# 8-wide-head attention: the ones column packed with the values, the maxima half a step further ahead, and a third pair of stacks

## The edit

The value tile has 32 columns for each head, of which 8 hold values. Now one of the free columns holds ones, so that `weighted` gives the sum of the exponentials beside the values; to make room, its heads go to two column blocks of the products' bank, and `sums` is gone. The products are copied to SBUF by ScalarE, turned by two TensorE transposes (`turn_products`), divided on VectorE with queries on the partitions (a reciprocal of 16 columns and two products of 64), turned back by a third transpose (`turn_mixed`) and copied by ScalarE to `ot` (`by_channel`). The first half of the scores and maxima is now made one sequence earlier than before, and the order of the work within a step is changed on TensorE, VectorE and ScalarE. There are three pairs of stacks instead of two. The rows of `wo` are reordered on the host to fit. The setup no longer makes the tile of ones, fills the ones columns, and fills the third pair of stacks on VectorE.

```diff
@@ setup
+                for t in range(QUAD):
+                    at = SUM_AT[t]
+                    nc.gpsimd.memset(m.v_pad[p][:].rearrange("k b (c t) w -> k (b c) t w", t=QUAD)[:, :, t, at:at + 1], 1.0)
...
+            nc.vector.memset(m.k_stack[2][:], 0.0)
+            nc.vector.memset(m.q_stack[2][:], 1.0)
@@ attention8, sync
-            for u in range(2):
+            for u in range(STACKS):
                 masks(u)
...
-                if u > 1:
-                    sp.wait_ge(s.t_mm, 2 * G * (u - 1))
+                if u >= STACKS:
+                    sp.wait_ge(s.t_mm, 2 * G * (u - STACKS + 1))
                     masks(u)
@@ scalar
+            def products(n):
+                act.wait_ge(s.o_mm, n + 1)
+                if n > 1:
+                    act.wait_ge(s.o_turned, n - 1)
+                nc.scalar.copy(o_sb[n % 2][:], o_ps[:, 0:2 * T].rearrange("p (c t) -> p c t", t=T)).then_inc(s.o_sb, 1)
+
+            def by_channel(n):
+                g, b = n // G, n % G
+                act.wait_ge(s.mixed_turned, n + 1)
+                if b == 0 and g > 1:
+                    act.wait_ge(s.out_mm, g - 1)
+                nc.scalar.copy(ot[g % 2][:, T * b:T * (b + 1)], o_ps[:, 2 * T:3 * T]).then_inc(s.ot, 1)
...
             for n in range(NB):
                 k, g, b = n + AHEAD, n // G, n % G
-                if k < NB:
-                    norm(k)
                 exps(n, 0)
+                if n > 0:
+                    products(n - 1)
+                if n > 2:
+                    by_channel(n - 3)
+                if not rotate and g + 2 < NG and b == 1:
+                    evacuate(g + 2, 0)
+                exps(n, 1)
                 if k < NB:
                     modulate(k)
                 if not rotate and g + 2 < NG and b == 1:
-                    evacuate(g + 2, 0)
                     evacuate(g + 2, 1)
-                exps(n, 1)
+                if k + 1 < NB:
+                    norm(k + 1)
@@ vector
             def divide(n):
-                g, b = n // G, n % G
-                dve.wait_ge(s.o_mm, n + 1)
+
+                dve.wait_ge(s.o_turned, n + 1)
+                turned = tr_ps[:, 2 * T:4 * T]
+                sums = bass.AP(turned.tensor, turned.offset + SUM_AT[0],
+                               [list(turned.ap[0]), [T + SUM_AT[2] - SUM_AT[0], 2], [32, NQ], [1, 2]])
+                nc.vector.reciprocal(recip[:].rearrange("p (b c a) -> p b c a", b=2, c=NQ), sums).then_inc(s.recip, 1)
+                dve.wait_ge(s.recip, n + 1)
                 if n > 0:
-                    dve.wait_ge(s.o_free, n)
-                nc.vector.reciprocal(recip[:], o_ps[:, T:2 * T]).then_inc(s.recip, 1)
-                dve.wait_ge(s.recip, n + 1)
-                if b == 0 and g > 1:
-                    dve.wait_ge(s.out_mm, g - 1)
-                nc.vector.tensor_tensor(ot[g % 2][:, T * b:T * (b + 1)], o_ps[:, 0:T], recip[:],
-                                        ALU.mult).then_inc(s.o_free, 1)
+                    dve.wait_ge(s.mixed_turned, n)
+                for b in range(2):
+                    values_in = turned[:, T * b:T * (b + 1)].rearrange("p (c w) -> p c w", w=32)[:, :, 16 * b:16 * (b + 1)]
+                    scale = recip[:, DH * b:DH * (b + 1)].rearrange("p (c a) -> p c a", a=2)
+                    nc.vector.tensor_tensor(
+                        mixed[:, 64 * b:64 * (b + 1)].rearrange("p (c a d) -> p c a d", c=NQ, a=2),
+                        values_in.rearrange("p c (a d) -> p c a d", a=2),
+                        scale.unsqueeze(3).to_broadcast([128, NQ, 2, DH]), ALU.mult).then_inc(s.mixed, 1)
...
+            tops(1, 0)
             for n in range(NB):
                 g, b = n // G, n % G
+                if n + 1 < NB:
+                    tops(n + 1, 1)
+                between(g, b, 1)
+                if n + 1 < NB:
+                    top_by_head(n + 1)
                 if n > 1:
                     divide(n - 2)
-                if n + 1 < NB:
-                    tops(n + 1, 0)
+                if n + 2 < NB:
+                    tops(n + 2, 0)
                 between(g, b, 0)
-                if n + 1 < NB:
-                    tops(n + 1, 1)
-                    top_by_head(n + 1)
-                between(g, b, 1)
@@ tensor
                 for t in range(QUAD):
                     for c in range(NQ):
-                        h = QUAD * c + t
-                        nc.tensor.matmul(o_ps[32 * c:32 * c + 32, 0:T], v_pad[n // G % 3][:, n % G, h, :],
-                                         probs[n % 2][:, T * h:T * (h + 1)], start=t == 0, stop=t == QUAD - 1)
...
+                        h, block_at = QUAD * c + t, T * (t // 2)
+                        last = nc.tensor.matmul(o_ps[32 * c:32 * c + 32, block_at:block_at + T], v_pad[n // G % 3][:, n % G, h, :],
+                                                probs[n % 2][:, T * h:T * (h + 1)], start=t % 2 == 0, stop=t % 2 == 1)
+                last.then_inc(s.o_mm, 1)
+
+            def turn_products(n):
+                pe.wait_ge(s.ht, min(n + 2 + AHEAD, NB))
+                pe.wait_ge(s.top_t, min(n + 3, NB))
+                pe.wait_ge(s.o_sb, n + 1)
+                if n > 0:
+                    pe.wait_ge(s.mixed, 2 * n)
+                for b in range(2):
+                    last = nc.tensor.transpose(tr_ps[:, T * (2 + b):T * (3 + b)], o_sb[n % 2][:, b, :], m.ident[:])
+                last.then_inc(s.o_turned, 1)
+
+            def turn_mixed(n):
+                pe.wait_ge(s.mixed, 2 * n + 2)
+                pe.wait_ge(s.o_sb, min(n + 2, NB))
+                if n > 0:
+                    pe.wait_ge(s.ot, n)
+                nc.tensor.transpose(o_ps[:, 2 * T:3 * T], mixed[:], m.ident[:]).then_inc(s.mixed_turned, 1)
...
+            scores(1, 0)
             for n in range(NB):
                 g, b = n // G, n % G
-                more, front = n + 1 < NB, g + 2 < NG
+                front = g + 2 < NG
+                if n + 1 < NB:
+                    scores(n + 1, 1)
                 scores_by_key(n, 0)
-                if more:
-                    scores(n + 1, 0)
-                if n + AHEAD < NB:
-                    transposed(n + AHEAD)
+                if n > 2:
+                    turn_mixed(n - 3)
+                if n > 0:
+                    weighted(n - 1)
+                if n > 1:
+                    turn_products(n - 2)
+                if n + 1 < NB:
+                    turn_tops(n + 1)
+                if n + 2 < NB:
+                    scores(n + 2, 0)
+                scores_by_key(n, 1)
                 if b == 1 and front:
                     project(g + 2, 1 if rotate else 2)
                 if b == 2 and front:
                     project(g + 2, 3)
                 if b == 3 and g > 0:
                     project_out(g - 1)
-                if n > 0:
-                    weighted(n - 1)
-                if more:
-                    scores(n + 1, 1)
-                scores_by_key(n, 1)
-                if n > 0:
-                    sums(n - 1, 0)
-                if more:
-                    turn_tops(n + 1)
-                if n > 0:
-                    sums(n - 1, 1)
+                if n + AHEAD < NB:
+                    transposed(n + AHEAD)
                 if b < 3 and front and (rotate or b != 1):
                     project(g + 2, 2 * b)
...
```

More of the change, by code:

```diff
@@ L39 @@
 KS = 64
+STACKS = 3
 HJ = H // 2
+SUM_AT = (16, 17, 0, 1)
 assert 1 + DH * sum(n for _, _, n in RUNS) <= KS
@@ L119, in setup @@
         idle_ps = ps("idle_ps")
-        s = sems(ctx, nc, "setup", "cond_in", "mod_in", "x_in0", "x_in1", "x_in2", "x_in3", "rows_in", "mask_in", "w_in", "made", "others", "silu", "mod_mm", "mods",
+        s = sems(ctx, nc, "setup", "cond_in", "mod_in", "x_in0", "x_in1", "x_in2", "x_in3", "rows_in", "mask_in", "w_in", "made", "zero", "others", "silu", "mod_mm", "mods",
                  "tables", "gates", "masks", "bn", "stats", "scratch", "spread", "chain")
@@ L157, in _ @@
             nc.gpsimd.memset(m.same_head[:], 1.0).then_inc(s.made, 1)
-            nc.gpsimd.memset(m.ones8[:], 0.0).then_inc(s.made, 1)
             nc.gpsimd.memset(m.ones64[:], 1.0).then_inc(s.made, 1)
-            pool.wait_ge(s.made, 6)
+            pool.wait_ge(s.made, 5)
             nc.gpsimd.affine_select(out=m.ident[:], in_=m.ident[:], compare_op=ALU.is_equal, fill=0.0, base=0,
@@ L164, in _ @@
             for r in range(2):
-                pool.wait_ge(s.made, 7 + r)
+                pool.wait_ge(s.made, 6 + r)
                 nc.gpsimd.affine_select(out=m.pair_row[DH3 * r:DH3 * (r + 1), :, :], in_=m.pair_row[DH3 * r:DH3 * (r + 1), :, :],
@@ L168, in _ @@
                                         channel_multiplier=1).then_inc(s.made, 1)
-            pool.wait_ge(s.made, 9)
+            pool.wait_ge(s.made, 8)
             nc.gpsimd.affine_select(out=m.same_head[:], in_=m.same_head[:], compare_op=ALU.is_ge, fill=0.0, base=0,
```

(117 more changed lines are left out.)

4 lines of the change are left out of this document (2 added, 2 removed).

## The program it belongs to

```python
h = _ada_norm(x, cond, ln1_g, ln1_b, ada1_w, ada1_b)
q = _split_heads(h @ wq + bq)          # 16 heads of 8
k = _split_heads(h @ wk + bk)
v = _split_heads(h @ wv + bv)
q = _apply_rotary(q, sin, cos)
k = _apply_rotary(k, sin, cos)
scores = jnp.einsum('bhqd,bhkd->bhqk', q, k) / np.sqrt(HD).astype(np.float32)
scores = jnp.where(attn_mask[:, None, None, :], scores, -jnp.inf)
attn = jax.nn.softmax(scores, axis=-1)
out = jnp.einsum('bhqk,bhkd->bhqd', attn, v)
out = out.transpose(0, 2, 1, 3).reshape(x.shape[0], x.shape[1], H)
x = residual + out @ wo + bo
```

## Where the time went without the edit

| | before |
|---|---|
| time, median of 3 | 1355.95 us |
| the profiled execution, its own time | 1355.46 us |
| its span in the trace | 1353.7 us |
| PE (TensorE matmul) busy | 1183.3 us, 87% |
| PEld (TensorE weight load) busy | 818.9 us, 60% |
| DVE (VectorE) busy | 790.0 us, 58% |
| ACT (ScalarE) busy | 631.7 us, 47% |
| POOL (GpSimd) busy | 286.3 us, 21% |

### Profiler output for the unedited kernel

How to read it: one execution, slowest core, us unless ns; L and a number is a source line. 1 busy time by engine, 2 the same in 40 slices (tenths; PEclk the granted TensorE clock), 3 DMA queues, 4 the chain that set the end, 5 groups by cost and what they waited for, 6 DMA issues and landing times. The chain is left out here.

```text
span 1353.7 us, 35138 instructions
## 1 busy us (share of the span) xinstructions
PE 1183.3 (87%) x13914; PEld 818.9 (60%) x13914; DVE 790.0 (58%) x1575; ACT 631.7 (47%) x1081; POOL 286.3 (21%) x307
## 2 busy tenths in 40 slices
PE   5699898798789888799886689999999999999698
PEld 2356656566356666456675456666676666666466
DVE  6578888633267778545487645555555556555322
ACT  2144443353354544343377555455544545553163
POOL 6435432010334250011364300000000000000131
PEclk9899999999799999999999899999999999998899
DMA  7543443000444442000100201111111111111101
GB/s 260 120 95 88 102 101 74 2 1 0 108 95 96 109 108 62 1 1 0 63 2 1 124 17 36 41 34 31 31 39 39 31 31 31 40 37 32 32 24 39
DMA packets 41472, 73.72 MB, mean 54 GB/s; under 512 B 8144, under 2 KB 29072, under 8 KB 37776
## 3 DMA queue, kind: packets, MB, share of 16 engines
q1 hardware_dynamic: 40880, 71.17, 21.2%
q10 hardware_dynamic: 480, 0.96, 0.2%
HBM read 40.59 MB, written 14.73 MB: 41 GB/s over the span
## 5 line engine op out<-in xcount | busy, mean ns | idle before, releaser
L569 DVE TENSOR_REDUCE top<-att_s_ps 128x8 f32<-128x1024 f32 x128 | 156.2, 1220 | 66.9 <-PE att_s_ps L706 66.9
L1732 PE MATMUL att_m_ps<-att_ht,w 128*128 128x256 f32 x512 | 121.0, 390 | 13.1 <-ACT att_ht L1567 13.1
L489 ACT ACTIVATE att_probs<-att_t_ps,all_masked_cols 128x1024 f32<-128x1024 f32 x64 | 71.3, 1115 | 114.3 <-PE att_t_ps L733 114.3
L487 ACT ACTIVATE att_probs<-att_t_ps,all_masked_cols 128x1024 f32<-128x1024 f32 x64 | 71.3, 1115 | 104.8 <-PE att_t_ps L733 104.8
L1732 PEld LDWEIGHTS att_m_ps<-att_ht,w 128*128 128x128 f32 x512 | 89.3, 189 | 36.8 <-ACT att_ht L1567 14.2
L1590 ACT ACTIVATE att_probs<-att_t_ps 128x512 f32<-128x512 f32 x128 | 71.4, 599 | 85.0 <-PE att_t_ps L1776 85.0
L1651 DVE RECIPROCAL att_recip<-att_sum_ps 128x512 f32<-128x512 f32 x32 | 107.3, 3353 | 3.8 <-PE att_sum_ps L1800 1.7
L1574 ACT COPY att_qk<-att_m_ps 128x512 f32<-128x512 f32 x128 | 75.0, 586 | 68.6 <-PE att_m_ps L1732 68.6
L1772 PEld LDWEIGHTS att_t_ps<-att_qk 64*128 64x128 f32 x1024 | 78.8, 189 | 45.5 <-issue 29.6
L1550 POOL TENSOR_TENSOR tokens<-tokens,att_gated_bias 128x256 f32 (+1 forms) x16 | 11.7, 729 | 407.4 <-DVE att_xn L303 407.4
L1772 PE MATMUL att_t_ps<-att_qk 64*128 64x128 f32 x1024 | 96.5, 307 | 0.4 <-DVE att_top_t L1635 0.4
(11 more groups left out here) (247 smaller groups left out, 2348.8 us busy)
## 6 DMA issues: line engine op xcount, KB each, us to landing
att_spread<-att_recip SPq DMA_DIRECT2D x256, 64.0 KB, 2.0
q_scratch<-att_q_parts SPq DMA_DIRECT2D x16, 384.0 KB, 3.2
k_scratch<-att_k_parts SPq DMA_DIRECT2D x16, 384.0 KB, 6.1
q_stack<-q_scratch SPq DMA_DIRECT2D x32, 192.0 KB
k_stack<-k_scratch SPq DMA_DIRECT2D x32, 192.0 KB
q_stack<-q_scratch SPq DMA_DIRECT2D x32, 128.0 KB
k_stack<-k_scratch SPq DMA_DIRECT2D x32, 128.0 KB
gates_l<-gate_scratch SPq DMA_DIRECT2D x1, 4096.0 KB, 12.0
```

Source lines behind the costliest of these rows:

```text
L569: nc.vector.tensor_reduce(top[n % 2][:].rearrange("p (r k) -> p r k", r=2)[:, :, QUAD * half:QUAD * (half + 1)], s_ps[:].rearrange("p (r h ...
L1732: last = nc.tensor.matmul(m_ps[i % 2][:, C * k:C * (k + 1)], m.w3[:, at:at + 128], ht[:], start=True, stop=True)
```

## A guess before measuring

TensorE was taken to set the pace, VectorE second, both now in one loop; 38 us gained less 3.5 of setup and 5 of drains is about 30 us, so 1326 us, range 1300 to 1348.

## Timing with the edit

Faster: a run takes 2.5% less time than it did.

With the change the program takes 1322.62 us (median of 4, 1319.97 to 1326.95) against 1356.41 us before (median of 4): a ratio of 0.975, with a 95% interval of 0.9719 to 0.9782, or 34 us less. The profiled execution took 1321.08 us; its span is 1319.4 us.

The account below looks back on a forecast made before the run.

Parts of the forecast that it names:

- TensorE sets the pace, and the packing takes about 0.5 us net off each sequence: Stages of 8-wide heads: matmuls with ones, 1.29 us a sequence, leave TensorE; three transposes, 0.75 us together, come in.
- With the maxima's turn moved back, most of its wait of 0.34 us goes: TensorE's one named wait, 0.34 us a sequence, mostly goes as the maxima's turn comes behind the weighted values.
- Not the whole gain, as TensorE and VectorE form one loop of 5.2 to 5.7 us: Scores, reduction, turn, cast, division and second reduction form a loop, so 0.6 of 0.85 us a sequence counts, 38 us.
- The way to slower that was named: Division delays next scores, added copies and turns wait: 6.2 us a sequence, about 1370 us; slower given 0.08.
- VectorE's division itself: On VectorE the reciprocal shrinks from 128 to 16 columns and the product splits in two: about 0.5 us gained.
- The third pair of stacks: nothing, as the stacks were rarely waited for: Third pair of stacks fills earlier, but stacks were rarely waited for, so it was counted as gaining nothing.
- Given back: 3.5 us of memsets in the setup and 2.5 us in each drain: Two more VectorE setup memsets, 1.77 us each, and a longer chain ending both stages, some 2.5 us each.

## Afterwards

### Why the prediction came true in its total, and where steps of it failed

The main cause of the 34 us is that the sums of the exponentials no longer cost TensorE matmuls of their own. With that packing alone, in the old order and with two pairs of stacks, the kernel took 1333.2 us against 1355.2, 22 us of the 34. TensorE was then busy 41.7 us less in the two loops (from the first to the last scores by key of each stage) and idle 13.3 us more, so the gain is work that left TensorE and no shorter wait. The remaining 10 to 12 us come from the new order and the third pair of stacks together: with the packing, the third pair without the order brought nothing that can be told (1331.7 us), and the order without the third pair cost 35 us.

- **TensorE sets the pace, and the packing takes about 0.5 us net off each sequence** (1.29 us of matmuls with ones out, three turns of 0.75 us in). Right in kind: the turns took 0.78 us, and with the packing alone the two loops shrank by 28 us, 0.44 us in each of 64 sequences. But that is a larger fall of the work, 0.65 us, less longer waits, 0.21 us.
- **With the maxima's turn moved back, most of its wait of 0.34 us goes, so that work and waits both give.** This step failed in the sum. The wait went to 0.0, but TensorE's idle time in the two loops did not fall: it was 40.9 us before and 42.1 after. New waits took its place, 10.1 us for the scores by query and 4.0 us for a projection in 130 us. The gain of 0.72 us a sequence is all busy time, 0.74 us, where the prediction had 0.5. Without the packing, too, the new order with three pairs gained 15 us and took it from busy time (332.3 to 315.1 us in the loops, against the third pair alone), for the most part as the matmuls with ones took 1.06 us a sequence in one run instead of 1.29 in two. On top of the packing the order does save waiting. In the old order the matmuls with ones had filled the time in which VectorE reduced and cast the maxima; without them the wait for the reduction rose from 7.2 to 11.4 us in the same 130 us, and 3.5 us of waiting for the cast came on top. The new order takes away both, and the idle time of 52 to 54 us comes back to 42.
- **Not the whole gain, as TensorE and VectorE form one loop of 5.2 to 5.7 us: 0.6 us counted in each of 64 sequences, 38 us.** It was 0.72 us, 46 us. The loop is real but less strict than supposed: a sequence took 5.0 us in the second stage (157.0 us for 31.5 sequences), below the loop's lower end, and 0.35 us added to VectorE's division in every sequence, 22 us in all, made the kernel 10 us longer. The way to slower that was named, a division that holds back the next scores, is there but small: the scores wait 5.2 us for the reduction in 130. VectorE's division itself got 0.64 us shorter, where 0.5 was counted.
- **The third pair of stacks: nothing, as the stacks were rarely waited for.** This step failed outright. It was read from the waits of the old order and carried over to the new one. Alone on the kernel before, the third pair does nothing but cost 4 us, and with the packing in the old order it makes no difference. But with the packing and the new order, two pairs took 1368.3 us, 46 us more than three and slower than before the change. A refill may begin when the last scores by key of the group two back are done, and takes 17.6 to 19.2 us from there. The kernel before wants the stack 18.4 to 22.1 us after that moment, the change after 14.0 to 17.8. With two pairs TensorE then waited 43.5 us for stacks in the two stages. The third pair is what lets the order be changed. The forecast total does not show this miss, since the pair was part of the change.
- **Given back: 3.5 us of memsets in the setup and 2.5 us in each drain.** The drains cost some 1.2 us each. The first loop starts 7.0 us later, at 70.2 us instead of 63.2: 1.4 us of it came with the packing alone (64.6 us), 2.8 with the third pair on top (67.4) and 2.8 with the new order, in which half of the next scores is made before the first step. The two memsets were priced alike, at the 1.77 us of a zero fill; the one that writes 1.0 took 3.47 us, as its row has 4096 bf16 elements where the zero fill's has 2048 uint32. The Trainium skill, "VectorE: DVE Perf Modes", section "Zero memsets can be issued as uint32 (trn2)", says that a memset takes a cycle per element whatever the type, and that zeros may be written four bytes at a time; the trace agrees: twice the elements, 3.47 against 1.76 us.

So the total of 1326 us came out near 1322.6 in part by luck. Two errors leaned against each other: the loops gave 8 us more than counted, and the give-back outside them was 12 us (46 less 34) instead of 8.5. And the loops' gain was made up otherwise than supposed, of more work saved and of no waiting saved.

With two pairs in the new order the 46 us are accounted for. The loops were 49.5 us longer: 32.8 us more idle time, which the added waits for stacks explain, and 16.7 us more busy time for the same matmuls, at a mean granted clock of 0.93 and 0.90 in the two loops instead of 0.97.

What is left open: the packing also made VectorE's division shorter, and no run has the packing with the old division. As TensorE's idle time rose with the packing, no shorter wait made its gain, but how much longer the waits would have become with the old division is not known. Nor is it separated why the work fell by 0.74 us a sequence, when 1.29 out and 0.78 in give 0.51; the turns' rows overlap their neighbours', so they may add less than their own time.

### What to carry to other kernels

A buffer that nobody waits for today is no evidence that one more buffer is worthless after a reordering: work that runs further ahead takes its input earlier, so set the moment at which a buffer comes free, and the time that a refill takes from there, against the moment at which the new order wants it: here 17.6 us at the least against 14.0 to 17.8. The Trainium skill, "Trainium Kernel Development and Optimization", section "Best Practices", advises to "Double-buffer for performance"; here two buffers did for the old order, and the third was worth 46 us in the new one. And work that is removed from an engine may have been covering another engine's latency: without a new order, the waits that it hid come into the open, 13 us of them here. When a wait in the rows goes to zero, add up the engine's idle time before counting it as won: here it had moved.

### What the runs showed of the hardware that was not expected

A memset on VectorE of 128x8 KB took 1.76 us with zeros (2048 uint32 a partition) and 3.47 us with bf16 ones (4096).

Thirty-two matmuls with ones (weights of 128x32 ones, 128x128 f32 streamed) took 1.06 us in one run and 1.29 us in two runs of 16 with other work between.

Where TensorE had to wait for its stacks, 2.8 to 4.6 us at each of six groups in a row, the granted clock fell to its lower level (1.2 GHz) at every one of the waits: in one such place TensorE was busy 1.57 us of 5, and in the next 5 us the clock was 0.50 of full speed (2.4 GHz). In the same stage of the change, with less than 1 us of such waits, it stayed at 1.00 for 145 us. So a wait cost more than its own length: beside 32.8 us of added idle time, the same matmuls were busy 16.7 us longer.
